# Graph attention on one core: the softmax over 14 units of edges at once, and the output half 22 units later

**Profile.** One profiled execution on the slowest core, in us unless ns is written; L12 is line 12 of the kernel. 1 busy time (PEld: TensorE's weight loads), 2 busy tenths in 40 slices (PEclk: granted clock), 3 DMA queues, 4 the chain that ended last, 5 costly groups with the idle time before them and its releaser, 6 DMA issues. The chain is left out here.

```text
span 2304.5 us, 50250 instructions
## 1 busy us (share of the span) xinstructions
PE 1939.2 (84%) x12179; PEld 1572.2 (68%) x12179; DVE 1733.1 (75%) x6173; ACT 1282.8 (56%) x2943; POOL 1675.5 (73%) x1677
## 2 busy tenths in 40 slices
PE   5887999999999999999466665777688888888885
PEld 4776888889999999999344444555455555555554
DVE  2665667677777777777577777999878888888885
ACT  2544555555555555565366665777655555555553
POOL 4666677777777777777477766777568888888885
PEclk9998999999999999999799996555599999999997
DMA  4879888788655665555477774555422222222220
GB/s 115 151 142 137 169 172 189 167 189 193 192 182 182 203 201 192 183 181 187 135 203 202 204 201 126 145 148 144 129 77 78 75 75 78 74 73 75 72 66 15
DMA packets 373968, 329.59 MB, mean 143 GB/s; under 512 B 95050, under 2 KB 286606, under 8 KB 373904
## 3 DMA queue, kind: packets, MB, share of 16 engines
q1 hardware_dynamic: 320052, 254.59, 41.5%
q0 software_dynamic: 50176, 73.50, 13.2%
q10 hardware_dynamic: 3696, 1.06, 0.2%
HBM read 136.63 MB, written 180.33 MB: 138 GB/s over the span
## 5 line engine op out<-in xcount | busy, mean ns | idle before, releaser
L982 POOL DMA_INDIRECT gs_l<-y_table,src_row x392 | 396.4, 1011 | 153.0 <-issue 95.0
L821 POOL DMA_INDIRECT gs<-in_x_dram,src_idx x196 | 199.7, 1019 | 131.1 <-issue 55.2
L1284 POOL DMA_INDIRECT out_dram<-fin_at,final_to x196 | 229.3, 1170 | 49.2 <-issue 49.2
L995 PE MATMUL pt_l<-ident,gs_l 128*128 128x128 f32 x392 | 109.2, 371 | 178.7 <-DMA gs_l<-y_table,src_row 176.8
L1268 POOL DMA_INDIRECT gs_at<-x_table,src_row x196 | 194.5, 993 | 75.2 <-issue 32.8
L832 POOL DMA_INDIRECT row_of_node<-slot_row,slot_to x196 | 193.5, 987 | 65.3 <-issue 65.0
L840 POOL DMA_INDIRECT src_row<-row_of_node,src_idx x196 | 196.7, 1003 | 59.7 <-issue 59.7
L825 POOL DMA_INDIRECT gd<-in_x_dram,dst_idx x196 | 188.9, 964 | 61.7 <-issue 61.7
L995 PEld LDWEIGHTS pt_l<-ident,gs_l 128*128 128x128 f32 x392 | 48.2, 172 | 254.1 <-issue 115.0
L787 DVE TENSOR_TENSOR u<-ob,cf 128x512 f32<-128x512 f32 x98 | 67.5, 689 | 192.6 <-PE ob L571 192.6
L550 PE MATMUL yb<-MG,r 128*128 128x128 f32 x1568 | 198.2, 282 | 0.0
(11 more groups left out here) (178 smaller groups left out, 5903.5 us busy)
## 6 DMA issues: line engine op xcount, KB each, us to landing
x_in<-in_x_dram SPq DMA_DIRECT2D x98, 256.0 KB
y_table<-y1s SPq DMA_DIRECT2D x98, 256.0 KB
y_table<-y2s SPq DMA_DIRECT2D x98, 256.0 KB
x_table<-x1s SPq DMA_DIRECT2D x98, 256.0 KB
out_dram<-fins SPq DMA_DIRECT2D x98, 256.0 KB
skip_in_l<-skip_rows SPq DMA_DIRECT2D x196, 128.0 KB
dst_wide<-dst_list SPq DMA_DIRECT2D x49, 256.5 KB
y_table<-rows_s SPq DMA_DIRECT2D x98, 128.0 KB
```

The source lines that it names most:

```text
L821: nc.gpsimd.indirect_dma_start(out=gs[h][:, j, :], out_offset=None, in_=a["x"], in_offset=bass.IndirectOffsetOnAxis(ap=m.src_idx[:, col:co ...
L982: nc.gpsimd.indirect_dma_start(out=gs[q][:, j, :], out_offset=None, in_=src_table, in_offset=bass.IndirectOffsetOnAxis(ap=m.src_row[:, col ...
L995: last = nc.tensor.transpose(pt[q % 2][:, j * P:(j + 1) * P], gs[q][:, j, :], m.ident[:, :])
L1284: nc.gpsimd.indirect_dma_start(out=out, in_=fin[q][:, j, :], in_offset=None, out_offset=bass.IndirectOffsetOnAxis(ap=m.final_to[:, col:col ...
```

**Old kernel.**

- time, median of 3 runs: 2306.74 us
- the profiled execution: time, span: 2306.2 us, 2304.5 us
- mean granted clock of TensorE: 0.921
- busy share of the span: TensorE, VectorE, ScalarE, GpSimd: 84%, 75%, 56%, 73%
- attention in the middle, 1850 to 2250 us: TensorE, VectorE, ScalarE, GpSimd busy: 348.6, 353.1, 226.1, 328.9 of 400 us
- its granted clock, and what its DMAs move: 1.00, 74 GB/s
- the kernel's end, 2250 to 2305 us: granted clock: 0.75
- first and last gather of attention start at: 1664.7 us, 2260.0 us

**Reference program.**

```python
Q = (V[src] @ Wq + bq).reshape(-1, H, HD)        # H = 8 heads of HD = 16
K = (V[dest] @ Wk + bk).reshape(-1, H, HD)
Vv = (V[dest] @ Wv + bv).reshape(-1, H, HD)
scores = einsum('ehd,ehd->eh', Q, K) / sqrt(HD) + E @ Wb + bb
m = segment_max(scores, dest)
ex = exp(scores - m[dest])
den = segment_sum(ex, dest)
alpha = ex / den[dest]
Hagg = segment_sum(alpha[..., None] * Vv, dest)
x = layernorm(x + Hagg.reshape(N, D) @ Wo + bo)
```

**Modification.** Scores of 14 units (a batch) are collected in one bank of PSUM, 8 rows for each unit, 112 in all: constant windows of 112 columns put each unit's eight heads into its rows. Maximum, exponential, sum and reciprocal then run once for 14 units. What has to pass from one unit to the next goes in two short products on TensorE, up to a scan over the 14 units on 8 partitions and down again, once for the maxima and once for the sums. Each of these steps is put one step behind the one that it needs. Values, weighing, output rows and layer norm of a unit follow `LAG` = 22 units behind its gather. The features are spread in place in `slots`; the bounds of the destinations come from the list in memory. The root is an Ln and an Exp on ScalarE. All loops of the stage are unrolled. The preparation makes the constants (128 x 2358 words), stores them to memory, and attention loads them. The diff is cut to its core.

```diff
+BG = 14
+BATCHES = UNITS // BG
+BP = BG * H
...
+LAG = BG + 8
...
+    m.att_consts = nc.dram_tensor("att_consts", (P, C_WIDE), F32).ap()
...
+            sp.wait_ge(att_made, 3)
+            sp.wait_ge(picks, 3)
...
+            sp.dma_start(m.att_consts, att[:, :]).then_inc(att_out, 16)
             sp.wait_ge(own_out, 16)
+            sp.wait_ge(att_out, 16)
...
+            pool.wait_ge(att_clear, 1)
+            pick = att[0:BP, C_SEL:C_SEL + BG * P].rearrange("p (k f) -> p k f", k=BG)
+            nc.gpsimd.memset(pick, 1.0).then_inc(picks, 1)
...
+            nc.vector.memset(att[:, :], 0.0).then_inc(att_clear, 1)
...
+            nc.vector.tensor_reduce(out=att[0:BP, C_HEAD:C_HEAD + H], in_=by_head[:, :, :, 0],
+                                    axis=mybir.AxisListType.X, op=ALU.add).then_inc(att_made, 1)
...
+        turned = bank("turned", [P, 512])
+        qk = [bank(f"qk{q}", [P, 512]) for q in range(2)]
+        batch_scores = [bank(f"scores{q}", [P, 512]) for q in range(2)]
+        sv = bank("sv", [P, 512])
+        rows = bank("rows", [P, 512])
+        links = bank("links", [P, 4, 2 * BG])
...
+            sp.dma_start(consts[:, :], m.att_consts).then_inc(consts_in, 16)
+            straight(UNITS, [(load_edges, -1), (load_bounds, 0)])
...
-            straight(UNITS, [(scatter, 5), (gather, -2), (root, 3)])
+            straight(UNITS, [(scatter, LAG + 5), (gather, -2)])
...
+            def scores(n, q):
+                b, k = n // BG, group_of(n)
+                pe.wait_ge(consts_in, 16)
+                pe.wait_ge(eT_ready, n + 1)
+                if n % BG == 0:
+                    reuse(pe, sc_ready, b - 1)
+                nc.tensor.matmul(batch_scores[b % 2][0:BP, 0:ET], window(C_BIAS, ED, k), eT[q][:, :],
+                                 start=(n % BG == 0), stop=False, skip_group_check=True)
+                pe.wait_ge(prod_ready, n + 1)
+                nc.tensor.matmul(batch_scores[b % 2][0:BP, 0:ET], window(C_HEADS, P, k), prod[q % 2][:, :],
+                                 start=False, stop=(n % BG == BG - 1), skip_group_check=True
+                                 ).then_inc(sc_done, 1)
+            def tops_up(b):
+                pe.wait_ge(top_ends, b + 1)
+                nc.tensor.matmul(links[0:H, 0, :], head_of, ends.rearrange("p a k -> p (a k)"),
+                                 start=True, stop=True).then_inc(top_up, 1)
...
+            def weights_and_values(n, q):
+                b, k = n // BG, group_of(n)
+                reuse(pe, va_ready, n)
+                nc.tensor.matmul(sv[:, ET:2 * ET], m.Wv[:, :], edges_of(n), start=True, stop=True)
+                pe.wait_ge(al_ready, b + 1)
+                nc.tensor.matmul(sv[:, 0:ET], pick[:, k, :], al[b % 2][:, :], start=True, stop=True
+                                 ).then_inc(sv_done, 1)
             def out_rows(n, q):
+                reuse(pe, u_ready, n)
                 pe.wait_ge(va_ready, n + 1)
-                reuse(pe, u_ready, n - 1)
...
-            pipeline(pe, UNITS, [(out_rows, 3), (scores, 1), (turn_sums, 2), (turn, 0), (project, 0), (spread_weights, 2)])
+            straight(UNITS, [(turn, 0), (project, 1), (out_rows, LAG + 1), (scores, 2), (at_end(tops_up), 4),
+                             (at_end(tops_down), 5), (at_end(sums_up), 7), (at_end(sums_down), 8),
+                             (weights_and_values, LAG)])
...
+            def root(n, q):
+                act.wait_ge(mv_ready, ER * n + ER)
+                nc.scalar.activation(lnv[q][:, :], mv[q][:, :, 1], ACT.Ln, bias=m.eps[:, 0:1]).then_inc(ln_ready, 1)
+                act.wait_ge(ln_ready, n + 1)
+                reuse(act, shift_ready, n - RING + 1)
+                nc.scalar.activation(rstd[q][:, :], lnv[q][:, :], ACT.Exp, scale=-0.5).then_inc(rstd_ready, 1)
...
+            straight(UNITS, [(norm, LAG + 4), (take_turned, 0), (root, LAG + 3), (at_end(exps), 6),
+                             (take_queries, 1), (at_end(take_scores), 2), (take_values, LAG)])
...
+            dve.wait_ge(consts_in, 16)
+            def spread_features(n, q):
+                reuse(dve, xd_ready, n)
+                first = first_edge(n)
+                nc.vector.tensor_tensor_scan(edges_of(n)[:, ::-1], m.same[:, first + 1:first + 1 + ET][:, ::-1],
+                                             edges_of(n)[:, ::-1],
+                                             m.slots[:, first + ET:first + ET + 1] if n else 0.0,
+                                             ALU.mult, ALU.add).then_inc(xd_ready, 1)
...
+            def local_tops(b):
+                dve.wait_ge(sc_ready, b + 1)
+                nc.vector.tensor_tensor_scan(mx[:, 0:ET][:, ::-1], pen[:, ::-1], sc[:, ::-1], -FAR,
+                                             ALU.add, ALU.max).then_inc(local_ready, 1)
...
+            def tops(b):
+                dve.wait_ge(top_up, b + 1)
+                nc.vector.tensor_copy(through[:, :], links[0:H, 0, BG:2 * BG]).then_inc(top_taken, 1)
+                reuse(dve, top_kept, b)
+                dve.wait_ge(top_taken, b + 1)
+                nc.vector.tensor_tensor_scan(top[b % 2][:, 0:BG][:, ::-1], through[:, ::-1],
+                                             links[0:H, 0, 0:BG][:, ::-1], top[b % 2][:, BG:BG + 1],
+                                             ALU.add, ALU.max).then_inc(top_ready, 1)
...
+            def weights(b):
+                dve.wait_ge(den_ready, b + 1)
+                nc.vector.reciprocal(rden[:, :], den[:, :]).then_inc(rden_ready, 1)
+                dve.wait_ge(rden_ready, b + 1)
+                reuse(dve, sv_done, BG * (b - 1))
+                nc.vector.tensor_tensor(al[b % 2][:, :], den[:, :], rden[:, :], ALU.mult).then_inc(al_ready, 1)
...
             def weigh(n, q):
-                dve.wait_ge(spread_done, n + 1)
                 dve.wait_ge(v_ready, n + 1)
                 reuse(dve, o_done, n - 1)
-                nc.vector.tensor_tensor(va[q % 2][:, :], spread[:, 0:ET], v[q][:, :], ALU.mult
+                nc.vector.tensor_tensor(va[q % 2][:, :], sv[:, 0:ET], v[q % 2][:, :], ALU.mult
...
-            pipeline(dve, UNITS, [(shifts, 4), (products, 1), (sums, 2), (last_maximum, 1), (spread_features, 0),
-                                  (add_bias, 3), (inverse, 2), (moments, 3), (weights, 2), (gather_moments, 3),
-                                  (maxima, 1), (guard, 3), (exponents, 1), (weigh, 2)])
+            straight(UNITS, [(add_bias, LAG + 2), (weigh, LAG + 1), (moments, LAG + 2), (spread_features, -1),
+                             (gather_moments, LAG + 2), (products, 1), (at_end(bounds), 2), (at_end(local_tops), 3),
+                             (at_end(tops), 4), (at_end(totals), 7), (at_end(maxima), 5),
+                             (at_end(exponents), 5), (at_end(partial_sums), 6), (at_end(sums), 8),
+                             (at_end(weights), 8), (shifts, LAG + 3)])
```

More of the change, by code:

```diff
@@ L36 @@
 FAR = 1e30
+BG = 14
+BATCHES = UNITS // BG
+BP = BG * H
+C_SEL = 0
+C_HEADS = C_SEL + BG * P
+C_BIAS = C_HEADS + BP + (BG - 1) * H
+C_GROUP = C_BIAS + BP + (BG - 1) * H
+C_HEAD = C_GROUP + BG
+C_HEADT = C_HEAD + H
+C_WIDE = C_HEADT + BP
+LAG = BG + 8
+assert UNITS % BG == 0 and BP <= P
 assert UNITS % 2 == 0 and RING % 2 == 0
@@ L195, in prepare @@
         iota_done = sem("iota_done")
+        att_clear = sem("att_clear")
+        picks = sem("picks")
+        groups = sem("groups")
         heads = sem("heads")
+        heads_turned = sem("heads_turned")
+        att_made = sem("att_made")
+        att_out = sem("att_out")
         w2_turned = sem("w2_turned")
@@ L229, in _ @@
                              ).then_inc(index_in, 16)
+            sp.wait_ge(att_made, 3)
+            sp.wait_ge(picks, 3)
+            sp.wait_ge(groups, 3)
+            sp.wait_ge(heads, 3)
+            sp.wait_ge(heads_turned, 1)
+            sp.dma_start(m.att_consts, att[:, :]).then_inc(att_out, 16)
             sp.wait_ge(own_out, 16)
+            sp.wait_ge(att_out, 16)
         loads = [
@@ new lines, in _ @@
+            pool.wait_ge(picks, 2)
+            nc.gpsimd.affine_select(out=pick, in_=pick, compare_op=ALU.is_ge, fill=0.0, base=HD - 1,
+                                    pattern=[[-P, BG], [-1, P]], channel_multiplier=HD).then_inc(picks, 1)
+            group = att[0:BP, C_GROUP:C_GROUP + BG]
+            nc.gpsimd.memset(group, 1.0).then_inc(groups, 1)
+            pool.wait_ge(groups, 1)
+            nc.gpsimd.affine_select(out=group, in_=group, compare_op=ALU.is_ge, fill=0.0, base=0,
+                                    pattern=[[-H, BG]], channel_multiplier=1).then_inc(groups, 1)
@@ L268, in _ @@
+            pool.wait_ge(groups, 2)
+            nc.gpsimd.affine_select(out=group, in_=group, compare_op=ALU.is_ge, fill=0.0, base=H - 1,
+                                    pattern=[[H, BG]], channel_multiplier=-1).then_inc(groups, 1)
+            sums = att[:, C_HEADS + (BG - 1) * H:C_HEADS + BG * H]
```

(177 more changed lines are left out.)

170 lines of the change are left out of this document (59 added, 111 removed).

**Forecast.** The prediction took GpSimd alone to bound attention: about 65 us saved over 98 units, less 8 and 4 us for constants and 18 us for both ends, about 35 us net. It forecast 2270 us, range 2237 to 2308.

**Effect.** New time over old: 0.9636, so faster.

The changed kernel takes 2224.68 us (median of 4 runs, 2223.04 to 2230.13) against 2310.86 us for the kernel before in the same runs: a ratio of 0.9636, 95% interval 0.9595 to 0.9676. It gave 86 us where 35 were forecast. The two profiled executions span 2304.5 and 2228.4 us, 76.1 us apart.

What follows compares the result with a forecast made beforehand.

Steps and rivals of the forecast that it cites:

- GpSimd alone should bind: Attention's steady step: GpSimd alone sets the unit, about 5.5 us, 0.67 less, over 98 units about 65 us.
- Two gathers of 0.99 and two scatters of 1.18 make about 5.5 us: GpSimd's attention unit without the power: these four transfers and four gaps of 0.3 us, from 6.19 us before.
- The costs: Constants and both ends of attention: about 8 us writing out, 4 us at the start, 18 us for the ends.
- The constants: 1.2 MB written behind the last preparation and read back before attention: about 8 us out, 4 us more at the start.
- the steps with one half only: Attention's ends: some 24 steps with gathers only and 24 with scatters only, charged 18 us for both.
- The chain of single banks: In attention's end steps, weights, copy, weighing and output rows: about 3.2 us a step, about 4.5 at the lower clock.
- The in-order waits could hold the step at 6.2 us: Rival for attention's steady step: waits across TensorE, ScalarE and VectorE leave the two costs alone, 2330 us; slower got 0.08.

**Why the prediction was right in its cause and short in its size.**

**The main cause.** A unit of attention costs what GpSimd's row of transfers costs, before and after: 6.19 us and 5.29 us, 0.90 us times 98 units = 88 us. Of the row, the power went (0.76 us, less 0.11 us because the first scatter's gap is 0.30 instead of 0.19), the two scatters shrank by 0.16 us each in the mean, nearly all of it in the second, and the gathers grew by 0.02 us each: 0.65 + 0.32 - 0.05 = 0.92. With the power alone put back on GpSimd the changed kernel took 2273.9 us, 49 us more, its unit 6.04 us. With the power alone taken from it the kernel before fell only to 0.9906 of its time, so the new order has a part in the gain; the last step below tells it.

**"GpSimd alone should bind": right.** In the steady part of the changed kernel GpSimd waits for nothing beyond its gaps of 0.30 us.

**"Two gathers of 0.99 and two scatters of 1.18 make about 5.5 us": this is the step that failed.** It took the scatter's 1.18 us as the price of a scatter. In the kernel before, that was the mean of two lengths, 1.05 for the first scatter of a unit and about 1.3 for the second, and the second was held. It began while VectorE's feature scan ran, and ended 0.80 us behind the scan:

```profile
2008.63 0.73 DVE L1456 TENSOR_TENSOR_SCAN xd_at<-goes_on_at,xd_at,ends_at 128x256 f32<-128x256 uint8 x1
2008.87 1.29 POOL L1284 DMA_INDIRECT out_dram<-fin_at,final_to  x1 [0.30 <-issue]
```

Undisturbed a scatter is 1.0 us. The change removes most of VectorE's operations with two inputs in SBUF, and the scatters fell to 1.02 us. That is 0.32 us a unit, 31 us of the stage, and nothing of it was in the sum; net of the longer gathers and of roundings the unit gave 88 us where 65 were forecast. Two idle scans put into each unit of the changed kernel cost 22 us more than two reciprocals of no smaller length, so it is not the load. Nor is it the kind of operation: in the pass over the nodes a transfer took 1.42 us under a sum of two SBUF inputs and 0.94 under the same sum with one input in PSUM. The SBUF — State Buffer page of the Trainium skill (Who interferes with whom) says that a VectorE instruction with two SBUF inputs contends with a GpSimd instruction that reads SBUF, and that the one that issues first blocks the other. The first half agrees with these runs, if the transfer's list of rows in SBUF is what it reads, which no run shows. The same section says that a probe saw no stall of a DMA under a `tensor_tensor`; here the 1.42 us against 0.94 decide the other way for indirect transfers. On the second half, with VectorE's scan moved behind the bias in the kernel before, a scan that began 0.08 us after a transfer (at 2003.39 against 2003.31) still held it to 0.81 us behind the scan's end, and one that began 0.086 us or more after it did not, so what decides lies inside the transfer, shortly after its start.

**The costs: charged 30 us, measured 15.** The constants cost 5.1 us in the preparation (8 charged). From 98 units of 6.19 us to the stage's 628.9 us there were 22 us of ends before, and from 98 units of 5.29 us to 550.8 us there are 32 after: 10 us more, where 4 for reading the constants back and 18 for the steps with one half only had been charged. The chain of single banks (each step's weights, copy, product and output rows in turn) is there, as forecast: behind the last gather a step took 3.5 us, where 3.2 to 4.5 were estimated, and GpSimd waited 33.4 us for normed rows.

**The sum.** -65 + 30 = -35 was forecast; -88 + 15 = -73 is what the same terms measured, and the stages between gave 3 us more: the 76 us by which the profiled executions differ. So 23 of the 41 us that were missed lie in the unit, 15 in the costs and 3 in stages that had no term. The medians differ by 86 us; the last 10 are not traced to any step.

**"The in-order waits could hold the step at 6.2 us": wrong for the changed kernel, true for the old one just below its limit.** The rival was that TensorE, ScalarE and VectorE hold the step by waiting for one another. With the power alone moved to ScalarE the old kernel fell to 0.9906 of its time, 6.03 us a unit. With VectorE's softmax cut to 16 of 256 columns besides, it stayed at 0.9906. Its step held a ring: TensorE waits for VectorE, which waits in the same step for ScalarE and TensorE. One hop moved a unit later left 0.9862; the wait went to the next hop. With a second hop moved too, it was 0.9643, the changed kernel's ratio, at 5.36 us a unit. So the power's move pays in full only where the order no longer closes such a ring, and the changed order, batches included, brings only 0.9876 while the power stays on GpSimd. What stays open: the ring is shown with the thin softmax only. With the full one VectorE, busy 361 of 400 us, also held the scatters, and whether the second hop would have sufficed there, and how much of the 22 units of lag is needed, was not tried.

**What to carry to other kernels.**

Before an engine's row is summed up at its mean durations, split the mean: where an operation has two clear lengths, look for what holds the longer one; a change that removes the holder shortens it. When the first limit of a pipelined step is taken away, look for the ring of waits within one step that lies just below it; here it lay 0.2 us under; in the kernel with the thin softmax, moving one hop only passed the wait on, and the second brought all of it. Time GpSimd by the starts of its transfers, gaps included, as the page Perfetto Trace Analysis of the Trainium skill (GPSIMD Engine Instruction) also advises; the starts here gave 6.19 and 5.29 us, which the medians bear out.

**What the runs showed of the hardware.**

- An indirect transfer of 128 rows took GpSimd 0.94 to 1.06 us undisturbed, behind a gap of 0.30 us (0.19 behind the power). If VectorE ran a scan or a sum with both inputs in SBUF as it began, it ended about 0.8 us after that operation: 1.29, 1.32, 1.42, 1.62 and 1.82 us were seen, the last across two scans in a row. A reciprocal with one input in SBUF left it at 0.97, and a scan and a sum with one input in PSUM at 0.94. A few transfers that began within some hundredths of a microsecond of such an operation went either way.
- The inverse root of 128 x 2 values took 0.76 us as a power on GpSimd, and 0.29 + 0.20 us as Ln and Exp on ScalarE in the changed kernel.
- A reciprocal of 112 x 256 took VectorE 1.75 us, where a scan over the same shape took 0.75 us.
